# Router weights folded into the hidden product of a mixture of experts, and one PSUM bank for all experts

**Profile.** How to read it: one execution, slowest core, us unless ns; L and a number is a source line. 1 busy time by engine, 2 the same in 40 slices (tenths; PEclk the granted TensorE clock), 3 DMA queues, 4 the chain that set the end, 5 groups by cost and what they waited for, 6 DMA issues and landing times. The chain is left out here.

```text
span 610.0 us, 9783 instructions
## 1 busy us (share of the span) xinstructions
PE 431.5 (71%) x3293; PEld 321.2 (53%) x3293; DVE 489.2 (80%) x905; ACT 258.1 (42%) x424; POOL 204.7 (34%) x167
## 2 busy tenths in 40 slices
PE   2388574838878556960006866858999999999993
PEld 0166563415444333440002555646888888887883
DVE  6574999698999888779996649985687779879875
ACT  1165875622100143689713297842422224224220
POOL 7812545655999400000300315652201211210011
PEclk9787787769999675975557987978899999999998
DMA  8100000001111110000000122220000000000000
GB/s 328 65 2 0 2 1 1 3 17 45 43 44 47 43 39 1 1 0 0 0 1 0 27 58 60 59 62 21 1 1 1 1 1 2 1 1 18 18 18 18
DMA packets 20637, 16.03 MB, mean 26 GB/s; under 512 B 2288, under 2 KB 19056, under 8 KB 20208
## 3 DMA queue, kind: packets, MB, share of 16 engines
q1 hardware_dynamic: 20592, 15.44, 7.9%
HBM read 14.39 MB, written 1.05 MB: 25 GB/s over the span
## 5 line engine op out<-in xcount | busy, mean ns | idle before, releaser
L1115 ACT ACTIVATE arena<-PS,small 128x512 f32<-128x512 f32 x64 | 44.0, 687 | 117.2 <-PE PS L1040 117.2
L1055 PE MATMUL PS<-t_moe,arena 128*128 128x128 f32 x512 | 70.0, 280 | 1.3 <-DVE arena L1223 1.3
L1055 PEld LDWEIGHTS PS<-t_moe,arena 128*128 128x128 f32 x512 | 65.4, 193 | 8.3 <-DVE arena L1223 4.5
L1223 DVE SCALAR_TENSOR_TENSOR arena<-PS,t_moe,arena 128x512 f32<-128x512 f32 x64 | 47.9, 749 | 26.4 <-issue 19.4
L668 POOL TENSOR_TENSOR arena<-arena 128x448 f32<-128x448 f32 (+17 forms) x56 | 60.3, 1112 | 18.6 <-DVE arena L706 17.8
L1243 DVE SCALAR_TENSOR_TENSOR arena<-PS,arena 128x128 f32<-128x128 f32 x192 | 53.6, 341 | 3.5 <-PE PS L1055 3.5
L469 POOL TENSOR_TENSOR arena<-arena,small 128x1024 f32<-128x1024 f32 x16 | 30.6, 1914 | 76.1 <-DVE small L500 41.6
L366 PE MATMUL PS<-arena 128*128 128x128 f32 x256 | 40.3, 323 | 22.4 <-ACT arena L423 22.4
L1038 PE MATMUL PS<-mod_high,powers 128*128 128x512 f32 x128 | 56.0, 437 | 0.0
L366 PEld LDWEIGHTS PS<-arena 128*128 128x128 f32 x256 | 38.8, 235 | 26.0 <-ACT arena L423 25.2
L1040 PE MATMUL PS<-mod_high,powers 128*128 128x512 f32 x128 | 50.7, 396 | 0.0
(11 more groups left out here) (261 smaller groups left out, 1023.0 us busy)
## 6 DMA issues: line engine op xcount, KB each, us to landing
chosen<-w_subject SPq DMA_DIRECT2D x64, 64.0 KB, 1.7
chosen<-w_category SPq DMA_DIRECT2D x64, 64.0 KB, 1.8
t_moe<-moe_w SPq DMA_DIRECT2D x1, 1625.5 KB, 13.4
X<-x_fm SPq DMA_DIRECT2D x1, 1024.0 KB, 7.0
chosen<-x_tm SPq DMA_DIRECT2D x1, 1024.0 KB, 9.0
out<-arena SPq DMA_DIRECT2D x4, 256.0 KB, 2.3
t_attn<-attn SPq DMA_DIRECT2D x2, 321.5 KB, 9.7
t_ffn<-ffn_w SPq DMA_DIRECT2D x1, 576.0 KB, 10.9
```

The source lines that it names most:

```text
L1055: ins = pe.matmul(to[:, t * P:(t + 1) * P], HH[u % 3][:, t * P:(t + 1) * P], w, start=k >= 2 or (k == 0 and t == 0), stop=k >= 2, skip_gro ...
L1115: act.activation(SB[u % 3], bank(2 + u % 2), ACT.Silu, bias=gbias[:, k:k + 1]).then_inc(mo["s"], 1)
L1223: dve.scalar_tensor_tensor(HH[u % 3], bank(u % 2), bias, SB[u % 3], ALU.add, ALU.mult).then_inc(mo["hh"], 1)
```

**Timings so far.**

| what | value |
|---|---|
| median of 3 runs | 610.27 us (604.25 to 611.98) |
| span of the profiled execution | 610.0 us |
| busy over the span: PE, DVE, ACT, POOL | 431.5, 489.2, 258.1, 204.7 us |
| 475 to 500 us, in the expert stage: PE, DVE, ACT, POOL busy | 25.00, 19.87, 6.33, 5.99 of 25 us |
| granted TensorE clock in that stretch | 1.00 |
| hidden (L1223), mean of 64 | 749 ns |
| up-gate matmuls (L1038, L1039, L1040), 128 each | 56.0, 50.5, 50.7 us busy |

**Computes.**

```python
for j in range(C):
    gate = xf @ router_W[j] + router_b[j]
    _, ids = jax.lax.top_k(gate + gate_bias[j], 2)          # of E = 6 experts
    weights = softmax(where(sel, gate, -inf))
    h = einsum('nh,ehi->eni', xf, exp_Wup) + exp_bup
    h = silu(einsum('eni,eij->enj', h, exp_Wg) + exp_bg) * h
    eo = einsum('eni,eih->enh', h, exp_Wdown) + exp_bdown
    combined = einsum('ne,enh->nh', weights, eo)
    s = (xf @ share_Wup + share_bup).reshape(-1, 2, I)
    s = silu(s @ share_Wg + share_bg) * s
    y = xf + combined + (s @ share_Wdown + share_bdown).sum(axis=1)
    xf = y * rsqrt(mean(y * y) + EPS) * norm_w[j]
```

**Change tried.** The router weights of a chunk, already transposed for the biases, are split in a high and a low part (`weights_apart`, VectorE). For each routed expert one matmul with a constant selection matrix spreads its row of weights over all 128 partitions (`spread_weights`, TensorE), ScalarE copies that from PSUM to SBUF (`spread_out`), and GpSimd multiplies the hidden product by it (`weigh_hidden`); the two shared halves are added there and take one down product. All down products of a chunk and the biases now add up in PSUM bank 6, and `combine` is gone. The up product has three PSUM banks, and TensorE forms up-gate products two units ahead. The order of the units changes to 0 to 7. The weights of both attention layers share one buffer, the second load waits for the first attention's end, and some semaphores are merged.

```diff
-        ORDER = [2, 0, 1, 3, 4, 5, 6, 7]
+        ORDER = [0, 1, 2, 3, 4, 5, 6, 7]
...
+        UPS = (0, 1, 4)
+        def up_bank(u):
+            return bank(UPS[u % 3])
+        def gate_bank(u):
+            return bank(2 + u % 2)
...
             def up_gate(u):
...
+                if u >= 3:
+                    pe.wait_ge(mo["hh"], u - 2)
                 if u >= 2:
-                    pe.wait_ge(mo["hh"], u - 1)
+                    pe.wait_ge(mo["s"], u - 1)
...
+            def spread_weights(u):
+                n, _, k = unit(u)
+                if k < 2:
+                    return
+                v = routed(n, k)
+                if k == 2:
+                    pe.wait_ge(mo["wT"], n + 1)
+                if v:
+                    pe.wait_ge(mo["wb"], v)
+                pe.matmul(bank(5), spread[0:64, (k - 2) * P:(k - 1) * P], chunk(wparts, n % 2)[0:64, :],
+                          start=True, stop=True).then_inc(mo["wb_ps"], 1)
             def down(u):
...
+                if k == 0:
+                    return
+                if k == 1:
+                    pe.wait_ge(mo["weighed"], (E + 1) * n + 1)
+                    if n:
+                        pe.wait_ge(mo["y"], n)
+                    w = MW["Sdn"]
                 else:
+                    pe.wait_ge(mo["weighed"], (E + 1) * n + k)
+                    w = piece(MW["Wdn"], k - 2)
                 for t in range(TPC):
+                    ins = pe.matmul(bank(6)[:, t * P:(t + 1) * P], HW[u % 3][:, t * P:(t + 1) * P], w,
+                                    start=k == 1 and t == 0, stop=False, skip_group_check=True)
                 ins.then_inc(mo["dn_ps"], 1)
...
             def beside(n, k):
...
                 if k == 7:
+                    biases(n)
+                    if n + 1 < NCH:
+                        weights_transposed(n + 1)
 
             up_gate(0)
             pe.wait_ge(l2["h"], CH)
             logits(0)
+            up_gate(1)
+            weights_transposed(0)
             for u in range(ALL):
-                if u + 1 < ALL:
-                    up_gate(u + 1)
+                if u + 2 < ALL:
+                    up_gate(u + 2)
+                    spread_weights(u + 2)
+                down(u)
                 beside(u // UN, u % UN)
-                down(u)
...
+            def spread_out(u):
...
+                act.activation(WB[v % 3], bank(5), ACT.Copy).then_inc(mo["wb"], 1)
...
+            def weigh_hidden(u):
...
+                pool.tensor_tensor(HW[u % 3], HH[u % 3], other, ALU.add if k == 1 else ALU.mult)\
+                    .then_inc(mo["weighed"], 1)
...
-            def combine(u):
...
+            def weights_apart(n):
+                high, low = chunk(wparts, n % 2)[0:8, :], chunk(wparts, n % 2)[32:40, :]
+                wt = chunk(HOT, n % CH)[0:8, :]
+                dve.wait_ge(mo["wT_ps"], n + 1)
...
+                link(dve.tensor_copy(wt, bank(7)[0:8, :]))
+                link(dve.tensor_copy(high, wt))
+                dve.tensor_tensor(low, wt, high.bitcast(f32), ALU.subtract).then_inc(mo["wT"], 1)
...
+            logit(0)
+            choose(0, (0,))
             for u in range(ALL):
                 n, at_k, _ = unit(u)
                 hidden(u)
-                if u == 0:
-                    logit(0)
-                if u < 3:
-                    choose(0, (u,))
-                if u == 3:
+                if u < 2:
+                    choose(0, (u + 1,))
+                if u == 1:
                     weights(0)
-                    combine(0)
-                if u > 3:
-                    combine(u - 1)
+                    weights_apart(0)
...
+                if at_k == 7 and n + 1 < NCH:
+                    weights_apart(n + 1)
```

More of the change, by code:

```diff
@@ L102, in program @@
         t_const, t_cond = sb("t_const", width(CONST)), sb("t_cond", width(COND))
-        t_attn = [sb("t_attn0", width(ATTN)), sb("t_attn1", width(ATTN))]
+        t_attn = [sb("t_attn", width(ATTN))] * 2
         t_ctx, t_ffn, t_sel = sb("t_ctx", width(CTX)), sb("t_ffn", width(FFN)), sb("t_sel", width(SEL))
@@ L115, in program @@
         wT = sb("wT", 3 * FT * P)
+        spread, wparts = sb("spread", E * P, f32r), sb("wparts", 2 * CT, f32r)
         small = sb("small", 1280)
@@ L168, in program @@
                  "shifted", "exped", "recip", "normed", "probT", "o_ps", "o", "y_ps", "y", "scales", "emd") for i in range(2)]
-        c2 = mk("ctx", "ones", "h1_ps", "h1", "soma_ps", "soma", "scanned", "wg_ps", "wg", "gated", "mod_ps",
-                "mod", "mod_split", "zeroed", "lag_ps", "prod", "added", "temporal", "gate_ps", "gate", "somagate", "out_ps",
+        c2 = mk("ctx", "filled", "h1_ps", "h1", "soma_ps", "soma", "scanned", "wg_ps", "wg", "gated", "mod_ps",
+                "mod", "mod_split", "lag_ps", "prod", "added", "temporal", "gate_ps", "gate", "somagate", "out_ps",
                 "xc", "sq", "var", "std", "y", "y_ps", "yt", "bT_ps")
-        ff = mk("ffn", "w", "wT_ps", "wT", "amax", "amaxT_ps", "gmax", "gmaxb_ps", "scale", "hq", "up_ps", "copied",
+        ff = mk("ffn", "w", "wT_ps", "wT", "amax", "max_ps", "gmax", "scale", "hq", "up_ps", "copied",
                 "magic", "uq", "gq", "sig", "uint", "o", "down_ps", "x")
@@ L176, in program @@
         mo = mk("moe", "fuse_ps", "fuse_act", "fused", "logit_ps", "logit", "masked", "exped", "w", "wT_ps", "wT", "split",
-                "xhigh", "xsplit", "up_ps", "gt_ps", "s", "hh", "dn_ps", "eo", "acc_ps", "y", "sq", "ss", "rstd",
-                "normed", "tr_ps", "xf", "fin", "half")
+                "xhigh", "xsplit", "up_ps", "gt_ps", "s", "hh", "dn_ps", "acc_ps", "y", "sq", "ss", "rstd",
+                "normed", "tr_ps", "xf", "fin", "half", "wb_ps", "wb", "weighed")
         block = es.enter_context(nc.Block())
@@ L321, in ffn_weights_dve @@
         def ffn_weights_dve(dve):
+            link(dve.tensor_tensor(spread[0:64, :].rearrange("p (e d) -> p e d", e=E), over(K["ident"][0:64, 0:E], 2, P),
+                                   over(K["ident"][0:64, 32:32 + E], 2, P), ALU.add))
             dve.wait_ge(l_ffn, 16)
@@ L649, in ctx_pool @@
             first = COEF.rearrange("p (b s) -> p b s", s=S)
[L650 to L653, removed]
+            pool.memset(first[:, :, 1:S], 1.0).then_inc(c2["filled"], 1)
+            pool.memset(first[:, :, 0:1], 0.0).then_inc(c2["filled"], 1)
+            pool.memset(TPOOL, 0.0).then_inc(c2["filled"], 1)
+            pool.memset(TDVE, 0.0).then_inc(c2["filled"], 1)
             pool.wait_ge(a["tanh"], CH + 1)
-            pool.wait_ge(c2["zeroed"], 2)
+            pool.wait_ge(c2["filled"], 4)
             pool.tensor_tensor(powers[TR:P, :], POW[TR:P], powers[TR:P, :].bitcast(f32), ALU.subtract).then_inc(a["split"], 1)
@@ L674, in ctx_dve @@
         def ctx_dve(dve):
-            dve.wait_ge(c2["ones"], 2)
+            dve.wait_ge(c2["filled"], 2)
             link(dve.tensor_scalar(COEF, COEF, alpha_c, None, ALU.mult))
@@ L687, in ctx_dve @@
             dve.wait_ge(c2["gated"], 1)
-            dve.wait_ge(c2["zeroed"], 2)
+            dve.wait_ge(c2["filled"], 4)
             g3 = GATED.rearrange("p (b s) -> p b s", s=S)
@@ L773, in global_max_pe @@
             pe.wait_ge(ff["amax"], n + 1)
-            pe.transpose(bank(7)[0:1, 0:P], amc[:, n:n + 1], K["ident"]).then_inc(ff["amaxT_ps"], 1)
+            pe.transpose(bank(7)[0:1, 0:P], amc[:, n:n + 1], K["ident"]).then_inc(ff["max_ps"], 1)
             pe.wait_ge(ff["gmax"], n + 1)
             pe.matmul(bank(7)[:, P:P + 2], K["ones"][0:1, :], over(gsc[0:1, 2 * n:2 * n + 1], 1, 2), start=True, stop=True)\
-                .then_inc(ff["gmaxb_ps"], 1)
+                .then_inc(ff["max_ps"], 1)
         def global_max_dve(dve, n, part, one=None):
             dve.tensor_reduce(amc[:, n:n + 1], part, AX.X, ALU.max).then_inc(ff["amax"], 1)
-            dve.wait_ge(ff["amaxT_ps"], n + 1)
+            dve.wait_ge(ff["max_ps"], 2 * n + 1)
             dve.tensor_reduce(gsc[0:1, 2 * n:2 * n + 1], bank(7)[0:1, 0:P], AX.X, ALU.max).then_inc(ff["gmax"], 1)
-            dve.wait_ge(ff["gmaxb_ps"], n + 1)
+            dve.wait_ge(ff["max_ps"], 2 * n + 2)
             if one is None:
@@ L982, in program @@
         XF = region(N)
-        SB, HH = ([region(CT) for _ in range(3)] for _ in range(2))
-        ACC, Y, YSQ = region(CT), region(CT), region(CT)
+        SB, HH, HW = ([region(CT) for _ in range(3)] for _ in range(3))
+        WB = [region(CT) for _ in range(3)]
+        Y, YSQ = region(CT), region(CT)
         OUTT = [region(CT) for _ in range(2)]
@@ L1009, in source, with weights_ready, routed, downs @@
             return chunk(H if n < CH else XF, n % CH)
+        UPS = (0, 1, 4)
[3 more added lines that the diff above has]
+            return bank(2 + u % 2)
+        def weights_ready(n):
+            return 1 + (n >= CH) + (n >= CH + 2)
+        def routed(n, k):
+            return E * n + k - 2
+        def downs(u):
```

(172 more changed lines are left out.)

3 lines of the change are left out of this document (1 added, 2 removed).

**Outcome.** The kernel now needs 7.5% more time.

| | before | after |
|---|---|---|
| median | 610.5 us (4 runs, 604.25 to 611.98) | 655.55 us (4 runs, 653.0 to 656.34) |
| span of the profiled execution | 610.0 us | 654.5 us |
| PE, DVE, ACT, POOL busy | 431.5, 489.2, 258.1, 204.7 us | 458.7, 464.9, 282.6, 277.3 us |

The changed kernel is slower: ratio 1.0755, 95% interval 1.0698 to 1.0812. VectorE is busy 24 us less, and that bought nothing. Measured from VectorE's first split of the stage's input to the end of its last instruction (422.01 to 607.19 us before, 422.91 to 651.75 after), the expert stage grew from 185.18 to 228.84 us, by 43.7 us. It is also the steadier measure: the moment at which it began varied from 417 to 425 us between the profiled executions of kernels that differ in the stage alone.

What follows compares the result with a forecast made beforehand. The prediction took TensorE to bound the kernel in the expert stage. Its terms, 3.6 (TensorE's work) + 9.9 (start) + 8.4 (boundaries) + 0.6 (tail) - 6.5 (idle won back), gave +16 us: 626 us, range 613 to 637.

Steps and rivals of the forecast that it cites:

- VectorE's weighted sums were off the path: Expert stage: the 53.6 us of VectorE's weighted sums taken away pay only where they made TensorE wait.
- the spreading products at 0.23 us each: TensorE in the expert stage: 48 added spreading products at about 0.23 us add 10.9 us.
- the boundaries at 8.4 us: Seven chunk boundaries: VectorE stands at the next weights' transposes before the next hidden product, about 1.2 us each, 8.4 us.
- the choice in two later chunks: Router choice on VectorE in two later chunks: the forecast's sum has no term for it.
- 6.5 us of idle time: TensorE, 425 to 600 us: work fills about 168.5 of 175 us, so about 6.5 us can be won back.
- an up-gate product of 1.36 us: Chunk boundaries: TensorE has one up-gate product of 1.36 us to cover VectorE's weight steps and hidden product.
- 0.91 us for each down product saved: TensorE: one down product fewer in each of 8 chunks, 8 x 0.91 us, takes 7.3 us away.
- 9.9 us of idle time at the start: Stage start: TensorE waits for the first router weights; first spreading product estimated at 443, about 9.9 us of it idle.
- GpSimd's multiply fits in the two-unit lead: Expert units: GpSimd's multiply, 1.04 us by the squares of the same shape, fits in the two-unit lead.
- The tail, +0.6 us: End of the kernel: the tail grows by about 0.6 us.
- the 3.6 us that were forecast for TensorE's added products: TensorE's own work: 10.9 us of spreading products added, 7.3 us of down products taken away, +3.6 us.

**Why the prediction was right in direction and wrong in size.**

The prediction was +16 us, 626 us with a range of 613 to 637. Measured were +45 us, 655.55 us, outside the range. Slower was right. So was the reading that VectorE's weighted sums were off the path: in the whole stage of the kernel before, TensorE's matmuls waited for VectorE only 1.6 us, and the weight loads, which run ahead of them, 5.7 us (in total, times, longest):

```profile
PE PS L1055 <- DVE arena L1223: 1.3, 3, 0.7
PE PS L1095 <- DVE arena L1310: 0.3, 1, 0.3
PEld PS L1055 <- DVE arena L1223: 4.5, 8, 1.1
PEld PS L1095 <- DVE arena L1310: 1.2, 2, 0.8
```

The main cause of the loss is that TensorE, which bounds the expert stage, lost its dense stream to three things: spreading products of 64 rows between products of 128, the next chunk's weights, for which VectorE stood while hidden products waited, and the router's choice, for which TensorE now waits. The stage, from VectorE's first split of its input to its last instruction, grew from 185.18 to 228.84 us, by 43.7. Undoing the three one on top of the other took back 36.9 of these. With the spreading product read from 128 rows instead of 64 the stage lost 9.3 us; with the next chunk's weights transposed ahead of the last down product, another 13.5 us; with the choice left out, another 14.1 us, 7.6 at the start and about 3.7 in each of the two later chunks with a choice. The ratio to the kernel before went from 1.0755 over 1.0617 and 1.0337 to 1.0117. The order matters: the costs cover one another, and what each gave back depends on which had been removed before it. The kernel before makes the same choice, and no run left it out there. But all of its waits for VectorE are the few us above, and in the three chunks concerned the kernel without the choice still took 1.0 to 1.4 us longer than the kernel before took with it.

The step that failed is the sum's pricing, in four of its terms: the spreading products at 0.23 us each (0.61 measured), the boundaries at 8.4 us (13.5), the choice in two later chunks at nothing (about 7.4), and 6.5 us of idle time to be won back, which did not come back.

Point by point:

- *The spreading products cost 48 x 0.23 us.* This term was mis-sized, and it was the largest error on TensorE's own time, about 18 us. A unit with such a product took 2.89 us and one without it 2.28 us: 0.61 us each, 29 us in all instead of 10.9. With 128 rows, and nothing else changed, the unit took 2.49 us; of the 18.7 us that this should have given back, the stage got 9.3, since other waits took their place. The weight load ahead of the product (190 ns, as any other) shows what gives way. With 64 rows it starts 0.32 us after the product before (458.58) and together with its own; with 128 rows it starts together with the product before (492.95) and runs under it:

```profile
458.90 0.18 PEld L1078 LDWEIGHTS PS<-wparts,spread 64*128 64x128 f32 x1 [0.35 <-issue]
```

```profile
492.95 0.19 PEld L1078 LDWEIGHTS PS<-wparts,spread 128*128 128x128 f32 x1
```

  The groups of the changed kernel say the same (busy us, mean ns, then idle us before it and what ended it):

```profile
L1078 PE MATMUL PS<-wparts,spread 64*128 64x512 f32 x48 | 24.8, 516 | 3.8 <-DVE wparts L1331 3.8
...
L1078 PEld LDWEIGHTS PS<-wparts,spread 64*128 64x128 f32 x48 | 9.1, 189 | 22.5 <-issue 14.3 <-DVE wparts L1331 7.5 <-ACT arena L1182 0.7
```

  14.3 us of the weight loads' idle time end with "issue", which means that nothing in the profile held the load back. The Trainium skill, "TensorEngine Tiling (Array Packing)", section Key Properties, says that a change of the tiling mode drains TensorE. The measured 0.61 against 0.22 us for 64 and 128 rows agrees with that; the drain itself is in no trace here. The sign was in the trace before: the biases' product, also of 64 rows, took 1.09 us to the next start (450.43 to 451.52), where the same eight records of 128 rows took 0.81 (456.16 to 456.97).

```profile
450.43 1.16 PE L1095 MATMUL PS<-t_moe,arena 64*128 64x128 f32 x8
451.52 1.16 PE L1055 MATMUL PS<-t_moe,arena 128*128 128x128 f32 x8
```

- *About 1.2 us at each of seven boundaries, 8.4 us.* The place and the sequence were right: VectorE stood at the transposes, and the routed unit behind took about 1.04 us too long. The size was wrong, because the lead did not come back at once. Once the spreading product had 128 rows, undoing this wait gave 13.5 us, 1.9 to 2.3 us in an ordinary chunk: the second routed unit, and the wait on GpSimd at the end of the chunk, had paid too. The forecast also let an up-gate product of 1.36 us cover part of each boundary and counted 0.91 us for each down product saved; by the starts at 454.70, 456.16 and 456.97 they are 1.46 and 0.81 us, and in the sum the two errors nearly cancel.

- *9.9 us of idle time at the start.* Right. TensorE waited 8.69 us for the weights, and the first spreading product came at 445.0 us, where 443 was forecast; the stage had begun 0.9 us later, and the products ahead of that one ran at a granted clock of 0.50. Leaving the choice out of the otherwise changed kernel brought that product 9.2 us earlier and the stage 9.45 us down.

- *GpSimd's multiply fits in the two-unit lead.* Half right. In the steady units nothing waited for it. It took 1.29 us instead of the 1.04 us taken from the squares, and wherever the lead had been used up, TensorE waited for it: 6.1 us in the changed kernel, 10.4 us with 128 rows. With the multiply on VectorE (128 rows kept) the stage was 6.8 us shorter; part of that may be VectorE's own instructions, which GpSimd then no longer held up.

- *6.5 us of idle time in the kernel before come back.* They did not. The profile of the kernel before counts TensorE as busy for 173.3 of the 175 us from 425 to 600, and its waits for VectorE in the whole stage are the 1.6 us shown above (5.7 by the weight loads). So there was less than 6.5 us for a longer lead to win, and new waits came in its stead.

- *The choice in two later chunks.* It was put at nothing, without a reason. These chunks took 29.2 us where the other four between the first and the last took 24.1 to 24.8 (before, 22.4 to 22.5 against 20.4 to 21.5). With the boundaries repaired, leaving the choice out gave about 3.7 us in each of the two. In the first of them, four of the choice's VectorE instructions took 4.73 us (1.33 before), beside three multiplies and one square on GpSimd. How much of the 3.7 us is this, and how much the choice's place between the hidden products, no run separates.

- *The tail, +0.6 us.* It was about 2.7 us: from the start of the last up-gate product to the end 17.2 us passed (637.32 to 654.5), and 14.5 before (595.46 to 610.0). With no up-gate products left to run, Silu, hidden product, multiply and down product stand in a row, and TensorE waited 1.89 us for the last multiply.

The last 6.7 us of the stage, which stay after the three undone costs, were not taken apart by a run, but the lengths of the parts say where they lie: about 3.2 us behind the start of the last up-gate product (14.88 against 11.73 us), 2.7 us in the two later chunks with logits together, and 1.0 us in the first chunk, whose logits took 4.82 instead of 3.63 us while the granted clock fell from 1.00 to 0.50. The other five chunks are together 0.2 us shorter than before, so the 3.6 us that were forecast for TensorE's added products do not show there as a loss.

**What to carry to other kernels.**

A small matmul added to a dense TensorE stream is not priced by its columns alone: where its number of rows differs from that of its neighbours, price it by a like product in the trace, or fill the rows with zeros. A lead of two units is only worth something if no engine in the chain stands in program order at something that TensorE delivers late; look for in-order waits at chunk boundaries, and move the producer forward. And undo costs in combination: here the cheaper product alone gave back 9.3 of the 18.7 us expected, and the earlier transposes on top of it 13.5 us where 7 were expected.

**What the runs showed of the hardware.**

VectorE's instructions with two SBUF operands are held up while GpSimd works on SBUF. The norm, mean ns in the groups after the change:

```profile
L1351 DVE SCALAR_TENSOR_TENSOR arena<-arena,t_moe 128x128 f32<-128x128 f32 x32 | 16.2, 565 | 4.4 <-POOL arena L1234 4.4
```

and with the multiply moved to VectorE:

```profile
L1350 DVE SCALAR_TENSOR_TENSOR arena<-arena,t_moe 128x128 f32<-128x128 f32 x32 | 9.1, 346 | 1.1 <-POOL arena L1218 1.1
```

Before the change it was 347 ns. The mean hides that single instructions stood while the others kept their time (ns, shortest, median and longest of the 32 after the change):

```profile
L1351 DVE SCALAR_TENSOR_TENSOR arena<-arena,t_moe x32: 339/343/1375, 474.8 to 650.6; 128x128 f32<-128x128 f32 x32
```

An instruction of the choice, 0.21 us long before the change, ended 0.07 us after the multiply that had started ahead of it:

```profile
532.75 1.28 POOL L1225 TENSOR_TENSOR arena<-arena 128x512 f32<-128x512 f32 x1 [1.68 <-DVE arena L1316]
...
532.92 1.18 DVE L1290 TENSOR_TENSOR arena<-arena 128x48 f32<-128x48 f32 x1
```

The Trainium skill, "SBUF — State Buffer", section "SBUF: two separate sides", says that VectorE and GpSimd share a port pair as an exclusive lock, which VectorE needs for two SBUF inputs. The trace agrees: 1375 against 343 ns, and the two ends at 534.10 and 534.03 us. The hidden product, which has one of its operands in PSUM, kept its time (746 ns, 749 before).

GpSimd's multiply of two different tiles took 1.29 us for 128x512, and its square of one tile 1.04 us, in the same kernel.
